# Two-layer cross-attention on one core: weighing units in groups of six instead of four, an earlier layer-0 output projection, later constant loads

**Trace summary.** One profiled execution on the slowest core, in us unless ns is written; L12 is line 12 of the kernel. 1 busy time (PEld: TensorE's weight loads), 2 busy tenths in 40 slices (PEclk: granted clock), 3 DMA queues, 4 the chain that ended last, 5 costly groups with the idle time before them and its releaser, 6 DMA issues.

```text
span 1528.0 us, 50721 instructions
## 1 busy us (share of the span) xinstructions
PE 1487.3 (97%) x20548; PEld 1060.5 (69%) x20548; DVE 1078.0 (71%) x2787; ACT 1116.9 (73%) x2501; POOL 920.4 (60%) x1036
## 2 busy tenths in 40 slices
PE   4799999999999999999999999999999999999997
PEld 2477667777667777667777667777667777667765
DVE  7676777676777676777676777676777676777653
ACT  4577777777777777777777777777777777777773
POOL 4366656656656665656656656666656656656643
PEclk9899999999999999999999999999999999999999
DMA  6533343333343333343333343332343333343211
GB/s 150 139 69 67 61 80 75 66 72 66 61 80 74 67 72 68 60 80 74 67 72 66 62 80 73 68 72 64 64 80 73 68 72 67 60 81 72 56 33 33
DMA packets 167208, 109.34 MB, mean 72 GB/s; under 512 B 82058, under 2 KB 166146, under 8 KB 166978
## 3 DMA queue, kind: packets, MB, share of 16 engines
q1 hardware_dynamic: 166978, 106.12, 34.0%
HBM read 21.32 MB, written 3.67 MB: 16 GB/s over the span
## 4 chain that ended last, share of the span: by engine, by line
PE 95%; DVE 2%; ACT 1%; issue 1%; DMA 0%; POOL 0%; POOLq 0%; ACTq 0%
PE proj L545 16%; PE proj L531 16%; PE ops L643 12%; PE proj L678 6%; PE sps L617 6%; PE sps L612 6%; PE ops L636 5%; PE proj L557 5%; PE sps L618 5%; PE mps L479 3%; PE mps L573 3%; PE proj L496 2%; PE mps L586 2%; PE sps L586 1%; PE ops L496 1%; PE proj L664 1%
## 5 line engine op out<-in xcount | busy, mean ns | idle before, releaser
L1386 POOL TENSOR_TENSOR KA<-k,KA 64x375 f16<-64x375 f32 x512 | 470.4, 919 | 318.4 <-ACT k L889 290.9
L946 ACT ACTIVATE prob<-sps 128x448 f32<-128x448 f32 (+1 forms) x768 | 396.7, 548 | 71.2 <-PE sps L612 38.4
L888 ACT ACTIVATE KA<-proj 64x375 f16<-64x375 f32 x512 | 244.8, 478 | 150.3 <-PE proj L531 147.2
L1162 DVE TENSOR_REDUCE mx<-mps 112x1 f32<-112x375 f32 x512 | 255.9, 541 | 118.8 <-PE mps L586 65.7
L1162 DVE TENSOR_REDUCE mx<-sps 112x1 f32<-112x375 f32 x448 | 222.7, 539 | 19.8 <-PE sps L586 19.8
L643 PE MATMUL ops<-V,prob 128*64 128x65 f32 (+3 forms) x6144 | 199.8, 221 | 0.0
L643 PEld LDWEIGHTS ops<-V,prob 128*64 128x64 f32 (+3 forms) x6144 | 186.5, 130 | 14.0 <-issue 6.3
L617 PE MATMUL sps<-qA,KA 128*128 128x112 f16 x1536 | 192.8, 214 | 3.5 <-DMA qB<-mT 2.4
L618 PE MATMUL sps<-qB,KB 128*128 128x112 f16 x1536 | 191.8, 214 | 0.0
L617 PEld LDWEIGHTS sps<-qA,KA 128*128 128x128 f16 x1536 | 146.8, 98 | 38.8 <-issue 14.0
L531 PE MATMUL proj<-ctxh,wh 128*128 128x375 f16 x512 | 167.3, 327 | 0.5 <-ACT k L889 0.5
(11 more groups left out here) (139 smaller groups left out, 3209.8 us busy)
## 6 DMA issues: line engine op xcount, KB each, us to landing
KB<-KA SPq DMA_DIRECT2D x64, 384.0 KB, 5.6
qA<-qh SPq DMA_DIRECT2D x128, 112.0 KB, 2.5
K<-kh SPq DMA_DIRECT2D x64, 192.0 KB, 5.1
ctx<-in_ctxT SPq DMA_DIRECT2D x32, 375.0 KB, 5.8
q<-qh SPq DMA_DIRECT2D x64, 112.0 KB, 3.0
KR<-kh SPq DMA_DIRECT2D x128, 48.0 KB, 2.0
K<-kl SPq DMA_DIRECT2D x32, 192.0 KB, 5.0
x<-in_x SPq DMA_DIRECT2D x32, 112.0 KB, 2.2
```

The costliest lines, as they stand in the source:

```text
L888: nc.scalar.activation(KA[r, 2 * t + half, 0:S], bank[r, 0:S], ACT.Copy)
L946: nc.scalar.activation(prob[0:rows, u % NPROB, :], sps[0:rows, u % 2, 0:G], ACT.Exp, scale=SCALE1 if layer else SCALE0).then_inc(exp_done[ ...
L1162: nc.vector.tensor_reduce(mx[layer][0:T, at:at + 1], bank, AX.X, ALU.max).then_inc(max_done[layer], 1)
L1386: nc.gpsimd.tensor_tensor(out, a, hi, ALU.subtract).then_inc(done, 1)
```

**Old kernel.**

| what | value |
|---|---|
| median of 3 runs | 1529.82 us (1529.06 to 1529.88) |
| time of the profiled execution | 1529.84 us |
| its span | 1528.0 us |
| granted TensorE clock, mean | 0.993 |
| TensorE busy | 1487.3 us (97%) |
| ScalarE busy | 1116.9 us (73%) |
| VectorE busy | 1078.0 us (71%) |
| GpSimd busy | 920.4 us (60%) |
| chain of work that ended last | TensorE 95%, VectorE 2%, ScalarE 1% |
| TensorE idle in the window from 700 to 747 us | 0.0 us |

**Computes.**

```python
# layer 0: Wq, Wk, Wv, Wo are made ternary: clip(round(W / (gamma + 1e-5)), -1, 1) * gamma
xn = layer_norm(x, ln_gamma, ln_beta)
q = xn @ Wq.T + bq; k = ctx @ Wk.T + bk; v = ctx @ Wv.T + bv       # 16 heads of 16
probs = softmax(einsum('bqhd,bkhd->bhqk', q, k) * 16 ** -0.5)
x1 = x + einsum('bhqk,bkhd->bqhd', probs, v) @ Wo.T + bo
# layer 1
normed = x1 * rsqrt(mean(x1 ** 2) + 1e-6) * norm_w
q = normed @ wq; k = ctx @ wk; v = ctx @ wv                        # 16 heads of 64
out = x1 + (softmax(q k^T) v) @ wo
```

**Modification.** The weighings of each layer are issued as two groups of six units instead of three groups of four. In the layer-1 part, `project_out0` now stands right behind the first group of six layer-1 weighings, which is the third group of a pass, and the score units, value, key and transpose work around the groups change places. On ScalarE `output0(0, n)` moves from behind the third exponential of layer 1 to ahead of the first, `output0(1, n)` from behind the fourth to behind the fifth, and the evictions of `key_tile0` and layer 1's first key tile move by one unit. The first two layer-1 exponentials get an explicit wait for the layer-0 weighings that used their buffers. Two sets of constants are loaded after the gathers of the first batch.

```diff
--- before.py
+++ after.py
@@ -327,12 +327,11 @@
 
             load_w1(0, wk1)
             sp.wait_ge(setup_ones, 1)
-            for j in range(4):
-                for rows in (32 * j, 32 * j + 16):
-                    sp.dma_start(bvp[rows:rows + 16, :], bv[j]).then_inc(const_in, 16)
-            with nc.allow_non_contiguous_dma(reason="64 single numbers, once"):
+            def load_bv(first):
                 for j in range(4):
-                    sp.dma_start(low_rows[32 * j + 16:32 * j + 32, :], ones[0:16, 0:1]).then_inc(const_in, 16)
+                    sp.dma_start(bvp[32 * j + first:32 * j + first + 16, :], bv[j]).then_inc(const_in, 16)
+
+            load_bv(0)
             sp.dma_start(nwp[:], norm_w).then_inc(const_in, 16)
             sp.dma_start(bob[0:T, :], bo.broadcast_to([T, C])).then_inc(const_in, 16)
 
@@ -446,6 +445,10 @@
             gather_queries0(0)
             load_w1(1, wq1)
             load_x(1)
+            load_bv(16)
+            with nc.allow_non_contiguous_dma(reason="64 single numbers, once"):
+                for j in range(4):
+                    sp.dma_start(low_rows[32 * j + 16:32 * j + 32, :], ones[0:16, 0:1]).then_inc(const_in, 16)
             rows0(0)
             load(1)
             body(None, 0, 1)
@@ -706,12 +709,12 @@
 
                 def w0(u):
                     if n is not None:
-                        for i in range(u, u + 4):
+                        for i in range(u, u + 6):
                             weigh(0, i, n)
 
                 def w1(u):
                     if b is not None:
-                        for i in range(u, u + 4):
+                        for i in range(u, u + 6):
                             weigh(1, i, b, n is not None)
 
                 def k1(j, ks=range(KT)):
@@ -730,61 +733,59 @@
                 v1(4, 0)
                 s0(4)
                 s0(5)
-                w0(0)
-                s0(6)
                 v1(4, 1)
                 if b is not None:
                     transpose_max1(b)
+                s0(6)
                 s0(7)
-                v1(5, 0)
+                w0(0)
+                s0(8)
+                s0(9)
                 if m is not None:
                     transpose_x(0, m)
-                s0(8)
-                s0(9)
-                w0(4)
+                v1(5, 0)
                 s0(10)
                 s0(11)
                 if b is None:
                     queries0(m)
                 v1(5, 1)
+                k1(0, (0,))
                 s1(0)
                 s1(1)
-                w0(8)
+                w0(6)
 
                 s1(2)
-                k1(0, (0,))
                 s1(3)
                 if b is not None and m is not None:
                     queries0(m)
                 s1(4)
                 k1(0, (1,))
                 s1(5)
-                w1(0)
-                s1(6)
                 if m is not None:
                     pe.wait_ge(ctx_split, m + 1)
                     key_tile0(0, m, 1 - parity)
-                s1(7)
+                s1(6)
                 if m is not None:
                     key_tile0(1, m, 1 - parity)
+                s1(7)
+                w1(0)
+                if n is not None:
+                    project_out0(n)
                 s1(8)
-                if n is not None:
-                    project_out0(n)
                 s1(9)
                 if m is not None:
                     value_tile0(0, m, 1 - parity)
+                k1(1, (0,))
+                s1(10)
+                k1(1, (1,))
                 if b is None:
                     value_tile0(1, m, 1 - parity)
-                w1(4)
-                s1(10)
-                k1(1, (0,))
                 s1(11)
-                k1(1, (1,))
-                if n is not None:
-                    transpose_x(1, n)
                 if b is not None:
                     transpose_out(0, b)
-                w1(8)
+                if n is not None:
+                    transpose_x(1, n)
+                w1(6)
 
                 if n is None:
                     transpose_out(1, b)
@@ -943,6 +944,8 @@
                 act.wait_ge(s_full[layer], b * 12 + u + 1)
                 if u >= NPROB:
                     act.wait_ge(prob_used[layer], b * 12 + u - NPROB + 1)
+                elif layer == 1 and u < 2 and b < LAST:
+                    act.wait_ge(prob_used[0], b * 12 + 12 + NPROB + u + 1)
                 nc.scalar.activation(prob[0:rows, u % NPROB, :], sps[0:rows, u % 2, 0:G], ACT.Exp,
                                      scale=SCALE1 if layer else SCALE0).then_inc(exp_done[layer], 1)
 
@@ -981,7 +984,7 @@
                         rsqrt(0, m)
                     if u == 3 and b is not None:
                         values1(3, b)
-                    if u == 6 and b is not None:
+                    if u == 5 and b is not None:
                         values1(4, b)
                         row_max1(b)
                     if u == 9 and m is not None:
@@ -990,6 +993,8 @@
                         split_ctx_hi(m, 1 - parity)
                 if b is not None:
                     values1(5, b)
+                if b is not None and n is not None:
+                    output0(0, n)
 
                 for u in range(12):
                     if b is not None:
@@ -997,18 +1002,18 @@
                     if m is not None:
                         if u == 1 and b is not None:
                             split_ctx_hi(m, 1 - parity)
-                        if u == 6 and b is not None:
-                            key_tile0(0, m)
-                        if u == 7 and b is not None:
-                            key_tile0(1, m)
-                    if n is not None and u in (2, 3):
-                        if b is None and u == 3:
+                        if u == 5 and b is not None:
                             key_tile0(0, m)
                             key_tile0(1, m)
-                        output0(u - 2, n)
-                        if b is None and u == 3:
-                            w1_part(2)
-                    if b is not None and n is not None and u == 4:
+                    if b is None and u == 2:
+                        output0(0, n)
+                        key_tile0(0, m)
+                        key_tile0(1, m)
+                    if n is not None and u == 4:
+                        output0(1, n)
+                    if b is None and u == 3:
+                        w1_part(2)
+                    if b is not None and n is not None and u == 5:
                         key_tile(1, 0, 1.0, 0.0, n)
                     if n is not None and u == 9:
                         rsqrt(1, n)
```

More of the change, by code:

```diff
@@ L766, in body @@
                     key_tile0(0, m, 1 - parity)
-                s1(7)
+                s1(6)
                 if m is not None:
                     key_tile0(1, m, 1 - parity)
-                s1(8)
+                s1(7)
+                w1(0)
                 if n is not None:
                     project_out0(n)
+                s1(8)
                 s1(9)
@@ L775, in body @@
                     value_tile0(0, m, 1 - parity)
+                k1(1, (0,))
+                s1(10)
+                k1(1, (1,))
                 if b is None:
                     value_tile0(1, m, 1 - parity)
-                w1(4)
-                s1(10)
-                k1(1, (0,))
                 s1(11)
-                k1(1, (1,))
+                if b is not None:
+                    transpose_out(0, b)
                 if n is not None:
                     transpose_x(1, n)
-                if b is not None:
-                    transpose_out(0, b)
-                w1(8)
+                w1(6)
                 if n is None:
```

**Effect.** Slower: a run takes 0.94% more time than it did.

The changed kernel takes 1543.82 us (median of 4 runs, 1543.03 to 1544.62), against 1529.44 us for the kernel before (median of 4, 1528.85 to 1529.88): 14.4 us more, a ratio of 1.0094 with a 95% interval of 1.0079 to 1.0109. The profiled execution took 1543.1 us, its span is 1541.3 us.

A forecast was written before the change was run, and what follows sets the result against it. The prediction took TensorE, 97% busy, to bound the kernel. Over 31 passes, 0.5 us saved on switches against 0.4 us of ScalarE waits gave -3 us, with -1 us at the start: 1526 us, range 1514 to 1535 us.

The forecast's parts named there:

- The earlier projection fits: Layer 0's output projection, issued earlier: its chain through VectorE has over 3 us until the transpose, so no cost.
- Two switches a pass fewer save 0.5 us: TensorE, into and out of tiled weighing: about 0.25 us a switch, one pair less in each layer.
- New waits for ScalarE give back 0.4 us: Per pass, the fifth layer-1 score unit stalls about 0.3 us, the eighth layer-0 score about 0.1 us.
- the sum: All passes: 31 x (-0.5 + 0.4) = -3 us, with -1 us at the start, giving 1526 us.
- The later constants: Start of the kernel: loading constants later can give at most about 1 us, once.
- The strongest way to the other side: ScalarE: seventh exponential waits for a later weighing, stalls reach 0.7 us a pass, 1536 us; slower by over 0.2%: 0.23.
- The rule that nothing of a pass matters but what stalls TensorE: Whole pass of about 47 us: only what shortens or stalls TensorE counts, some 31 times.

**Why the prediction was wrong.**

The forecast was 1526 us, 3 us less than before; measured were 1543.8 us, 14.4 us more.

**The main cause of the outcome** is one VectorE operation that is held up beside GpSimd in 14 full passes. It computes mean * mean + variance on a 112x1 column from two tensors in SBUF, and stands in the chain from layer 0's output projection to layer 1's transpose. The change moved this chain against GpSimd's list, so that the operation now begins within 0.07 us of the start of a GpSimd subtraction of about 0.9 us. It then takes 0.90 us in 14 passes, ending 0.01 us behind the subtraction, and 0.22 us in the 16 others. A pass with the hold takes 46.64 us instead of 45.9, and 14 times 0.74 us is 10.4 of the 14.4 us. With that one operation rewritten to take one tensor and two scalars, it took 0.27 us in every pass and the changed kernel 1533.5 us, 10.3 us less. The same rewriting of the kernel before changed nothing (ratio 0.9995, 0.9985 to 1.0004). That the 10.3 meets the 10.4 so well is in part luck: in the profiled executions the full passes gave 7.7 us, as the passes without a hold grew by 0.05 us or more.

That it is GpSimd which holds the operation is read from starts, ends and lengths; no run moved GpSimd's work. The Trainium skill, page "SBUF — State Buffer", section "Who interferes with whom", says that a VectorE instruction with two SBUF inputs contends with a GpSimd instruction that reads SBUF, and that the one issued second blocks fully. The trace agrees with the block: 0.90 us against 0.22 on VectorE, and where VectorE ran free the subtraction was the longer one, 0.88 or 0.89 us against 0.85. Which of the two was issued first does not show, as the VectorE operation has the earlier recorded start in both kinds of pass, by 31 to 45 ns where it is held and by 47 to 64 ns where it is free.

**"The earlier projection fits: its chain has over 3 us until the transpose."** This is the step that failed: the overlap that the prediction put at no cost. In a short pass TensorE has 3.85 us of work from the start of the projection to the place of the transpose (700.88 to 704.73). The chain needs 3.84 us (the normalised x ends at 704.72), and the transpose starts 0.15 us behind it in every full pass. So TensorE loses 0.14 us there even without the hold, at 704.87, and any delay in the chain reaches TensorE in full. In the kernel before the normalised x was ready 0.48 us ahead, 0.33 more than those 0.15. The prediction gave the length of the gap and never summed the chain to set against it. A reduction of 0.68 us put into the same chain in the old order cost 0.27 us a pass. In the changed order the 0.68 us of the hold cost 0.74: TensorE waits twice, 0.32 us for a bank that ScalarE evicts behind the chain's reciprocal root and 0.36 us for the normalised x, and the pass is 0.06 us longer elsewhere. No run put the projection alone back into its old place.

**Two switches a pass fewer save 0.5 us.** This was right. The weighing groups and their entries took 2.73 + 6.03 + 0.60 = 9.36 us of TensorE a pass before, and take 2.60 + 5.89 + 0.40 = 8.89 us now, 0.47 us less. One switch more in the kernel before cost 0.25 us a pass and 7.5 us in all. The Trainium skill, page "TensorEngine Tiling (Array Packing)", section "Key Properties", says that changing the tiling mode drains TensorE. The trace fits this: the group starts 0.14 us behind the last score matmul, where score matmuls start 0.05 us apart, and about 0.13 us more is lost behind it. No run shows that a drain is the cause.

**New waits for ScalarE give back 0.4 us.** The size was right (0.41 us), one reason was wrong. In a short pass the seventh and eighth layer-0 scores wait 0.19 us together, the ninth and tenth 0.08, the fifth layer-1 score 0.22: 0.49 us, against 0.08 before. The prediction blamed the last of these on the output eviction placed ahead of layer 1's first exponential. With that eviction put back the kernel did not get faster but 9.0 us slower (1542.5 against 1533.5 us). The eviction fills a gap in which ScalarE must wait anyway, 0.82 us when it is not filled, for the second layer-0 weighing group to release the shared buffers. The wait of 0.22 us stayed. With buffers of its own for each layer, on top of that, it went, and the kernel took 1535.6 us.

So without the hold the full passes are nearly even, 45.9 us against 45.87, where the sum had them 0.1 us shorter: 0.47 us saved, 0.41 lost to ScalarE and 0.14 at the transpose would make them 0.08 us longer, and 0.05 us of this is not accounted for. With the rewritten operation TensorE loses 0.20 us at the transpose instead of 0.14; the full passes took 45.95 to 46.01 us, together 4.6 us more than before, and the last pass 1.8 us more. The start and the end of that execution were 1.7 us shorter, which leaves the 4 to 5 us between it and the kernel before.

Two further terms were small or overlooked. The later constants were put at 1 us. The start was 0.8 us shorter, but this stretch differs by as much between kernels with the same start (83.2 and 84.6 us for two kernels with the old loads), so the gain is not shown. The last pass with a layer-0 batch has no projections of a further batch between its scores, so groups of six leave TensorE waiting for exponentials there, 1.2 us at one place (TensorE's timeline, the bracket is the idle time), and that pass costs 1.7 us more; the prediction looked at full passes alone, which it took to be about 47 us long where they take 45.87.

```profile
1483.34 0.22 PE L620 MATMUL sps<-qA,KA 128*128 128x112 f16 x1 [1.21 <-ACT prob L949]
```

The strongest way to the other side, as the prediction named it, was a ScalarE that falls further behind, up to 0.7 us of stalls a pass and 1536 us. The loss came from VectorE and GpSimd instead, and at 1543.8 us it lies beyond both that and the range, which ended at 1535 us. The rule that nothing of a pass matters but what stalls TensorE held; the pairs of operations that overlap in a new way on the engines off the path were not looked at.

**What to carry to other kernels.**

When a producer is moved nearer to its consumer, add up the chain between them, operation by operation on every engine, with the 0.15 us from the last of them to the matmul, and compare it with TensorE's work in the gap; over 3 us of gap says nothing until the chain's 3.84 us stand beside it. A short wait between matmuls may not show as idle time, so compare the distance from start to start with the usual one. Look for operations on such a chain that can be held by another engine, such as a VectorE operation with two SBUF tensors beside GpSimd work, and write them in a form that is not, even where the old schedule never hit the case. Before taking an early item in an in-order list for the cost, see whether the engine would have waited at that place anyway.

**What the runs showed of the hardware.**

- A 112x1 scalar_tensor_tensor with two SBUF inputs took 0.22 us free and 0.90 us beside a GpSimd tensor_tensor of 128x375. A few hundredths of a microsecond decide: it was held where it started 31 to 45 ns ahead of the subtraction by the records, free where it started 47 to 64 ns ahead, and then the subtraction took 0.88 or 0.89 us instead of 0.85. The tensor_scalar form with two scalars took 0.272 to 0.276 us in all 32 instances, and the subtraction stayed at 0.85 us.
- A transpose on TensorE that waits for a VectorE result starts 0.145 to 0.148 us behind its end, in the full passes of the five kernels in which it waits. A wait of 0.14 us does not show as idle time, as the recorded lengths of matmuls overlap; the distance from start to start shows it (0.24 us instead of 0.10).
- The hold alternates from pass to pass over most of the launch (45.9, 46.64, 45.9, ...), although every pass runs the same list.
- Group lengths of 0.91 and 1.30 us for four and six layer-0 units, and of 2.01 and 2.94 us for layer 1, put a weighing unit at about 0.195 and 0.465 us, with 0.13 and 0.15 us a group on top (0.91 - 4 x 0.195, 2.01 - 4 x 0.465), beside the 0.10 us of entry.
